# A graph layer's gather and sum: five of ten tiles of each part in two fp32r parts times a pure one-hot

## The diff under test

For every block but the first, tiles 2 to 6 of each part are treated in another way. ScalarE makes `upper_rows`, norm times row rounded to fp32r, and VectorE makes `lower_rows`, the rest. The tile's spread becomes a one-hot without norm in fp32r, and those of tiles 2 and 3, and of 4 and 5, are made by one comparison each, of two broadcast operands. TensorE multiplies both parts by the one-hot in fp32r. The ring of 17 buffers gives way to one of 6 for the other tiles, 3 buffers for pairs of one-hots and 4 for the two parts of the rows.

```diff
-    RING = 11
-    WIDE_FROM, WIDE = 2, 17
+    RING, HOTS, SPLITS = 6, 3, 4
+    SPLIT_ROWS = (2, 3, 4, 5, 6)
+    BATCHES = ((2, 3), (4, 5), (6,))
+    LOWER_ROW_LAG = 4
...
+            def lower_row(n):                                   # VectorE
...
+                dve.wait_ge(upper_rows_made, order_of[n] + 1)
+                dve.scalar_tensor_tensor(out=lower_rows[:, slot, :], in0=rows[:, step.row, :],
+                                         scalar=meta[:, b % SLOTS, 3, step.row:step.row + 1],
+                                         in1=upper_rows[:, slot, :].bitcast(F32),
+                                         op0=ALU.mult, op1=ALU.subtract).then_inc(lower_rows_made, 1)
...
-                        dve.tensor_scalar(spread_at(n)[:, 0:width], iota[:, 0:width],
-                                          key[:, b % SLOTS, step.column:step.column + 1],
-                                          meta[:, b % SLOTS, 3, step.row:step.row + 1],
-                                          ALU.is_equal, ALU.mult).then_inc(spreads_made, 1)
+                        if is_split[n]:
...
+                            if m == 0:
+                                dve.tensor_tensor(hot[:, k % HOTS, 0:many, 0:width],
+                                                  iota[:, 0:width].unsqueeze(1).broadcast_to([P, many, width]),
+                                                  key[:, b % SLOTS, step.column:step.column + many].unsqueeze(
+                                                      2).broadcast_to([P, many, width]),
+                                                  ALU.is_equal).then_inc(spreads_made, many)
+                        else:
...
+                    lower_row(n - LOWER_ROW_LAG)
...
+            def upper_row(n):                                   # ScalarE
...
+                act.wait_ge(*arrival(b, step.row))
+                split_left(act, n)
+                act.activation(upper_rows[:, order_of[n] % SPLITS, :], rows[:, step.row, :], ACT.Copy,
+                               scale=meta[:, b % SLOTS, 3, step.row:step.row + 1]).then_inc(upper_rows_made, 1)
...
                         pe.wait_ge(spreads_made, n + 1)         # TensorE
-                        if step.row not in arrived:
+                        if is_split[n]:
+                            pe.wait_ge(lower_rows_made, order_of[n] + 1)
+                        elif step.row not in arrived:
...
-                                ins = pe.matmul(
-                                    ps_a[:, g % OPEN, h, (begin - zero) * R:(stop - zero) * R],
-                                    rows[:, step.row, h * P:(h + 1) * P],
-                                    spread_at(n)[:, (begin - step.first) * R:(stop - step.first) * R],
-                                    start=opens[part] == n, stop=False, skip_group_check=True)
+                                left = ([half[:, order_of[n] % SPLITS, :] for half in (upper_rows, lower_rows)]
+                                        if is_split[n] else [rows[:, step.row, :]])
+                                for k, row in enumerate(left):
+                                    ins = pe.matmul(
+                                        ps_a[:, g % OPEN, h, (begin - zero) * R:(stop - zero) * R],
+                                        row[:, h * P:(h + 1) * P],
+                                        spread_at(n)[:, (begin - step.first) * R:(stop - step.first) * R],
+                                        start=opens[part] == n and k == 0, stop=False, skip_group_check=True)
```

More of the change, by code:

```diff
@@ L152, in build, with last_user_of @@
     ends_before = [sum(1 for end in ends if end < n) for n in range(len(flat))]
[L154 to L160, removed]
+    is_split = [b > 0 and step.row % PT in SPLIT_ROWS for b, step in flat]
+    split_steps = [n for n in range(len(flat)) if is_split[n]]
+    plain_steps = [n for n in range(len(flat)) if not is_split[n]]
+    order_of = {n: k for steps in (split_steps, plain_steps) for k, n in enumerate(steps)}
+    batch_starts = [n for n in split_steps if flat[n][1].row % PT in [batch[0] for batch in BATCHES]]
+    batch_of = {}
+    for k, n in enumerate(batch_starts):
+        for m, _ in enumerate(next(batch for batch in BATCHES if batch[0] == flat[n][1].row % PT)):
+            if n + m < len(flat) and is_split[n + m] and flat[n + m][0] == flat[n][0]:
+                batch_of[n + m] = (k, m)
+    def last_user_of(n):
+        if not is_split[n]:
+            return plain_steps[order_of[n] - RING] if order_of[n] >= RING else -1
+        k = batch_of[n][0] - HOTS
+        return max([m for m in batch_of if batch_of[m][0] == k]) if k >= 0 else -1
+    last_user = [last_user_of(n) for n in range(len(flat))]
+    hot_width = max((step.end - step.first) * R for n, (b, step) in enumerate(flat) if is_split[n])
+    hot_width = -(-hot_width // 16) * 16
     EVAC_LAG = 4
@@ L223, in build @@
         sample = sb("sample", [P, SC])
-        below = sb("below", [P, SC, BOUNDS])
         hit_row = sb("hit_row", [P, 2])
@@ L259, in build @@
         spread = sb("spread", [P, RING, WMAX])
+        hot = sb("hot", [P, HOTS, 2, hot_width], F32R)
+        upper_rows = sb("upper_rows", [P, SPLITS, F], F32R)
+        lower_rows = sb("lower_rows", [P, SPLITS, F], F32R)
         xr = sb("xr", [P, F])
@@ L269, in build @@
         flag_i = sb("flag_i", [1, 1], I32)
-        w_raw = sb("w_raw", [P, 2, KH, F])
         w_parts = sbf("w_parts", [P, R, KH, 2, F], F32R)
         a_hi = sbf("a_hi", [P, 2, KH, R, SB], F32R)
-        a_lo = sbf("a_lo", [P, 2, KH, R, SB], F32R)
+        a_lo_even = sbf("a_lo_even", [P, KH, R, SB], F32R)
+        early = ExitStack()
+        below = early.enter_context(nc.sbuf_tensor("below", [P, SC, BOUNDS], F32))
+        w_raw = early.enter_context(nc.sbuf_tensor("w_raw", [P, 2, KH, F], F32))
+        early.close()
+        a_lo_odd = sbf("a_lo_odd", [P, KH, R, SB], F32R)
+        a_lo = (a_lo_even, a_lo_odd)
         fast.close()
@@ L312, in build, with split_left @@
                                              for n in range(2 * SROW, 2 * SROW + 3 * BOUNDS, BOUNDS))
[L313 to L316, removed]
         def spread_at(n):
[L320 to L325, removed]
+            if is_split[n]:
+                return hot[:, batch_of[n][0] % HOTS, batch_of[n][1], :]
+            return spread[:, order_of[n] % RING, :]
+        def split_left(eng, n):
+            if order_of[n] >= SPLITS:
+                eng.wait_ge(tiles_summed, signals(split_steps[order_of[n] - SPLITS]))
         hit_cmp = z_rows.rearrange("p n f -> p (n f)")[:, 0:2 * SROW].rearrange("p (q e) -> p q e", q=2)
@@ L406, in build @@
         a_lower_made = sem("a_lower_made")
+        upper_rows_made = sem("upper_rows_made")
+        lower_rows_made = sem("lower_rows_made")
         rows_in = [sem(f"rows_in{n}") for n in range(GROUPS * SURE // 2)]
@@ L756, in lower_part @@
                     at_g = slice(g * GN, g * GN + nodes)
-                    dve.tensor_tensor(a_lo[:, b % 2, h, :, at_g],
+                    dve.tensor_tensor(a_lo[b % 2][:, h, :, at_g],
                                       ps_a[:, g % OPEN, h, 0:nodes * R].rearrange("p (n r) -> p r n", r=R),
@@ L760, in lower_part @@
                                           a_lower_made, 1)
+            def lower_row(n):
+                if not 0 <= n < len(flat) or not is_split[n]:
+                    return
+                b, step = flat[n]
+                slot = order_of[n] % SPLITS
+                dve.wait_ge(upper_rows_made, order_of[n] + 1)
[3 more added lines that the diff above has]
+                                         op0=ALU.mult, op1=ALU.subtract).then_inc(lower_rows_made, 1)
             def tile_block(b, sums, products, rows_):
@@ L787, in tile_block @@
                         width = (step.end - step.first) * R
-                        if last_user[n] >= 0:
+                        if last_user[n] >= 0 and not (is_split[n] and batch_of[n][1]):
                             dve.wait_ge(tiles_summed, signals(last_user[n]))
-                        dve.tensor_scalar(spread_at(n)[:, 0:width], iota[:, 0:width],
-                                          key[:, b % SLOTS, step.column:step.column + 1],
-                                          meta[:, b % SLOTS, 3, step.row:step.row + 1],
-                                          ALU.is_equal, ALU.mult).then_inc(spreads_made, 1)
+                        if is_split[n]:
+                            k, m = batch_of[n]
+                            many = sum(1 for other in batch_of if batch_of[other][0] == k)
+                            width = max((flat[n + a][1].end - flat[n + a][1].first) * R for a in range(many)) if m == 0 else 0
+                            if m == 0:
[5 more added lines that the diff above has]
+                        else:
+                            dve.tensor_scalar(spread_at(n)[:, 0:width], iota[:, 0:width],
```

(14 more changed lines are left out.)

## The program it belongs to

```python
transformed = jnp.einsum('ni,rio->rno', h, weight)
msg = transformed[rel_type, src] * norm
out = jax.ops.segment_sum(msg, dst, num_segments=h.shape[0])
x = _layernorm(x + out, axis=-1)
```

## The kernel as it stood

| what | value |
|---|---|
| median of 3 runs | 2056.02 us (2055.22 to 2057.16) |
| profiled execution: time, span | 2061.66 us, 2059.9 us |
| PE busy, PEld busy | 1947.5 us (95%), 1813.9 us (88%) |
| DVE, ACT, POOL busy | 1227.1 (60%), 268.6 (13%), 1540.8 us (75%) |
| mean granted PE clock | 0.993 |

### One profiled run, no edit

One profiled execution on the slowest core, in us unless ns is written; L12 is line 12 of the kernel. 1 busy time (PEld: TensorE's weight loads), 2 busy tenths in 40 slices (PEclk: granted clock), 3 DMA queues, 4 the chain that ended last, 5 costly groups with the idle time before them and its releaser, 6 DMA issues. The chain is left out here.

```text
span 2059.9 us, 33329 instructions
## 1 busy us (share of the span) xinstructions
PE 1947.5 (95%) x11962; PEld 1813.9 (88%) x11962; DVE 1227.1 (60%) x3388; ACT 268.6 (13%) x557; POOL 1540.8 (75%) x1649
## 2 busy tenths in 40 slices
PE   5899999999999999999999999998999999999998
PEld 4899999889888988998889888898998889889887
DVE  5766666565655565656565656565565656565653
ACT  1211111111111111111111111111111111111110
POOL 7777777777777777777777777777777777777774
PEclk8999999999999999999999999999999999999999
DMA  6534334333433343434443434344333434343332
GB/s 204 149 113 117 114 112 117 113 114 113 118 113 113 112 117 112 114 112 118 113 114 112 117 113 114 112 113 117 113 113 113 118 113 114 112 117 113 111 110 72
DMA packets 107712, 238.97 MB, mean 116 GB/s; under 512 B 31226, under 2 KB 55642, under 8 KB 107482
## 3 DMA queue, kind: packets, MB, share of 16 engines
q0 software_dynamic: 77760, 212.43, 36.1%
q1 hardware_dynamic: 29342, 21.02, 3.5%
q10 hardware_dynamic: 440, 3.32, 0.4%
HBM read 230.23 MB, written 9.72 MB: 116 GB/s over the span
## 5 line engine op out<-in xcount | busy, mean ns | idle before, releaser
L560 POOL DMA_INDIRECT rows<-in_x,idx x1614 | 1532.6, 950 | 492.1 <-issue 357.3
L988 PE MATMUL ps_a<-spread,rows 128*128 128x96 f32 (+7 forms) x5700 | 1062.5, 320 | 67.2 <-DMA rows<-in_x,idx 24.2
L988 PEld LDWEIGHTS ps_a<-spread,rows 128*128 128x128 f32 x5700 | 870.9, 192 | 144.1 <-issue 42.4
L947 PE MATMUL ps_z<-w_parts,a_hi 128*128 128x512 f32 x1568 | 808.1, 517 | 1.0 <-DVE a_lo L757 1.0
L757 DVE TENSOR_TENSOR a_lo<-ps_a,a_hi 128x512 fp32r<-128x512 f32 x392 | 251.6, 684 | 734.6 <-ACT a_hi L862 734.6
L791 DVE TENSOR_SCALAR spread<-ps_i,key,meta 128x192 f32<-128x192 f32 (+8 forms) x1290 | 517.4, 463 | 4.5 <-PE ps_a L988 4.5
L949 PE MATMUL ps_z<-w_parts,a_lo 128*128 128x256 f32 x1568 | 439.4, 280 | 0.0
L862 ACT ACTIVATE a_hi<-ps_a 128x512 fp32r<-128x512 f32 x392 | 212.5, 594 | 1604.5 <-PE ps_a L988 1604.4
L947 PEld LDWEIGHTS ps_z<-w_parts,a_hi 128*128 128x128 f32 x1568 | 298.8, 191 | 5.0 <-DVE a_lo L757 1.1
L949 PEld LDWEIGHTS ps_z<-w_parts,a_lo 128*128 128x128 f32 x1568 | 298.8, 191 | 1.8
L988 PE MATMUL ps_a<-w_raw,rows 128*128 128x208 f32 (+7 forms) x1452 | 271.7, 318 | 15.8 <-DMA rows<-in_x,idx 7.7
(11 more groups left out here) (75 smaller groups left out, 246.7 us busy)
## 6 DMA issues: line engine op xcount, KB each, us to landing
rows<-in_x,idx POOLq DMA_INDIRECT x1614, 2.8
xr<-in_x SPq DMA_DIRECT2D x48, 128.0 KB
out<-z_rows SPq DMA_DIRECT2D x48, 128.0 KB
w_raw<-in_L_gnn_weight SPq DMA_DIRECT2D x16, 256.0 KB, 3.2
raw<-packed SPq DMA_DIRECT2D x192, 20.0 KB
packed<-in_src ACTq DMA_DIRECT2D x1, 805.7 KB, 6.7
packed<-in_dst ACTq DMA_DIRECT2D x1, 805.7 KB, 7.9
packed<-in_edge_type ACTq DMA_DIRECT2D x1, 805.7 KB, 9.6
```

The costliest lines, as they stand in the source:

```text
L560: pool.indirect_dma_start(rows[:, row, :], None, x, bass.IndirectOffsetOnAxis(ap=index, axis=0)).then_inc(arrived, 16)
L947: pe.matmul(zk, a_hi[:, ak, h, r, :], w_parts[:, r, h, :, :].rearrange("p a f -> p (a f)"), start=n == 0, stop=False, skip_group_check=True)
L988: ins = pe.matmul(ps_a[:, g % OPEN, h, (begin - zero) * R:(stop - zero) * R], rows[:, step.row, h * P:(h + 1) * P], spread_at(n)[:, (begin ...
```

## A guess before measuring

The prediction took POOL's gathers to bind the kernel. From 2056 us it took 2.5 us off for the tail and added 33 us for delayed gathers: about 2086 us, range 2050 to 2135.

## Timing with the edit

The kernel now needs 1.2% more time.

The changed kernel takes 2081.25 us (median of 6 runs, 2079.82 to 2086.73) against 2056.34 us before (6 runs on the same chip): a ratio of 1.0125, 95% interval 1.0112 to 1.0139, so it is slower by 25 us. The profiled execution has a span of 2082.7 us against 2059.9 us, 22.8 us more.

A forecast was written before the change was run, and what follows sets the result against it.

The forecast's parts named there:

- POOL sets the pace, not TensorE at 95%: Whole kernel: POOL's 1,614 gathers, 0.95 us each with 0.30 us between, bind; TensorE, 95% busy in the sums, does not.
- Four narrow fp32r matmuls take 0.44 us or less instead of 0.70 us, and this is worth next to nothing here: TensorE's sums: each 208-column step gets lighter, about 250 us over some 957 steps, but off the binding chain.
- the fear that narrow fp32r matmuls cost as much as f32 ones: TensorE's sums: if fp32r matmuls under 256 columns cost that much each, TensorE would bind, the time far above the range.
- The subtraction delays a gather when they meet, about 0.035 us per operation, 33 us in all: VectorE against POOL: some 957 added subtractions of two SBUF operands, 0.4 us each, lengthen gathers through a shared port's lock.
- The tail behind the last gather shrinks by 2.5 us: Last sums, in the 25 us behind the last gather: gain of about 2.5 us at most, as last rows must land.
- The strongest way to the other side: VectorE's added operations follow the landing of rows, so they miss the gathers' sensitive instant: 2053 us; no separate chance given.

## Review

### Why the prediction was right

The prediction was 2086 us, slower, in a range of 2050 to 2135 us; 2081.25 us was measured. The main cause of the outcome: the new subtraction on VectorE, which makes the lower part of the rows, reads two operands from SBUF and holds up POOL's gathers, which bind the kernel. It raised the mean gather from 950 to 965 ns, 24.7 us over 1,614 gathers, of a loss of 25 us (1.2%). With one of its operands read from PSUM and all else left as it was, the changed kernel took 2057.99 us, against 2057.39 us for the kernel before on the same chip.

- *POOL sets the pace, not TensorE at 95%.* Right. With TensorE 141 us less busy in the changed kernel the last gather started 24.6 us later, not sooner, and with the gathers undisturbed (one operand from PSUM) TensorE at 1794.0 instead of 1947.5 us of busy time left the time at a ratio of 1.0001. In the page before, a busy share of 95% belonged to an engine that ran at POOL's heels.
- *Four narrow fp32r matmuls take 0.44 us or less instead of 0.70 us, and this is worth next to nothing here.* Right. The timeline of the changed kernel has such a step of TensorE, 208 columns wide, ahead of a product:

```profile
1010.84 0.26 PE L1048 MATMUL ps_a<-hot,upper_rows 128*128 128x208 f32 x1
1010.94 0.27 PE L1048 MATMUL ps_a<-hot,lower_rows 128*128 128x208 f32 x1
1011.05 0.27 PE L1048 MATMUL ps_a<-hot,upper_rows 128*128 128x208 f32 x1
1011.16 0.27 PE L1048 MATMUL ps_a<-hot,lower_rows 128*128 128x208 f32 x1
1011.27 0.41 PE L1002 MATMUL ps_z<-w_parts,a_hi 128*128 128x512 f32 x1
```

  From start to start it is 1011.27 - 1010.84 = 0.43 us. So the fear that narrow fp32r matmuls cost as much as f32 ones is answered too. The saving became waiting: 234.0 us of TensorE's idle time ends with the lower rows, which wait for ScalarE, which waits 1106.4 us for gathers.
- *The subtraction delays a gather when they meet, about 0.035 us per operation, 33 us in all.* The mechanism was right; the term was somewhat too large: 25.0 us over 958 operations is 0.026 us each. It was a third, by guess, of what sixteen wider subtractions in the first 75 us cost on average, and that reading was short: the prediction counted four lengthened gathers and 1.6 us, the trace has five and 1.9 us. The gather that it calls under way in fact began 0.10 us after the subtraction. In the changed kernel one gather in eight was held, for 0.13 us. That 33 came so near to 25 is in part luck: the same number of such operations, added alone to the kernel before, cost 62 us. The Trainium skill (SBUF — State Buffer, section "Who interferes with whom") says that a VectorE instruction with two SBUF inputs contends with a GpSimd instruction that reads SBUF. The runs agree: 62 us between two kernels that differ in whether one operand lies in SBUF or in PSUM. For the exclusive lock over whole instructions, which the section on the two separate sides states, the traces agree on VectorE's side only: a gather was held until about 0.13 us before the operation's end, at 0.48 us of length as at 0.69 us. On POOL's side they do not: where a `lower_rows` started in the middle of a gather (one in the changed kernel at 1213.33 us, inside a gather from 1212.76 to 1213.84 us), it took its usual 0.48 us, so neither waited for the other.
- *The tail behind the last gather shrinks by 2.5 us.* Not shown. It shrank by 1.8 us (25.4 to 23.6 us) in the profiled executions, but with the subtraction added alone and one operand in PSUM, and so with TensorE's sums unchanged, it was 23.5 us too; and in the time it can't be told from nothing.
- *The strongest way to the other side: the operations keep step with the gathers and miss the moment.* It did not come about, but the moment does matter: of the 62 us that the same number of such operations cost when added alone, 38.4 us fell on gathers that started within 0.075 us of an operation's start (245 gathers, 110 of them held), against 1.5 us in the changed kernel (41 gathers, 5 held). That is read from the two traces; no run shifted the moment by itself, and why a larger share was held in one kernel than in the other is open.

The granted TensorE clock, of which 1.0 is the upper of its two levels (2.4 GHz) and 0.5 the lower (1.2 GHz), fell from a mean of 0.993 to 0.942 in the changed kernel, in which TensorE waits more. It is no cause: with one operand from PSUM it was 0.944, and the time that of before.

### What to carry to other kernels

Before lightening the engine with the highest busy share, look for one that never waits: POOL's 75% with a constant 0.30 us between gathers was the bound, and TensorE's 95% was not. While GpSimd issues indirect gathers back to back, count VectorE operations with two SBUF operands, like these subtractions, as a cost to them, even if nothing waits for them and VectorE has room. One operand from PSUM removed the cost in both kernels in which it was tried, with a constant there; no run has ScalarE write `upper_rows` itself to PSUM. The cost depends on when the operations start relative to the gathers: the same number of them cost 25 us in one kernel and 62 us in another, so a price measured in one kernel can be off by more than a factor of two in the next.

### What the runs showed of the hardware that was not expected

- A gather is sensitive only around its start. A 128x256 subtraction of 0.48 us delays a gather that starts 0.075 to 0.325 us after it (179 of 180), holding it until some 0.35 us after the subtraction's start; one that starts 0.1 to 0.6 us after the gather's start delays nothing (none of 322 gathers in the changed kernel). A wider one did so once in the kernel before, where a gather at 29.89 us took 1.61 us and the subtraction of 0.67 us started at 30.00 us.
- An operation that starts together with the gather, from 0.025 us before to 0.085 us after its start, delays it in some cases and not in others: 85 of 216 with the operation added alone to the kernel before, none of 28 in the changed kernel.
- At the upper clock, fp32r matmuls of 208, 224 and 240 columns in the changed kernel start 0.11 us apart (medians), those of 256 columns 0.12 us: narrowing them from 240 to 208 columns brought nothing. The records of f32 matmuls of 96 columns also start 0.11 us apart. Each of these matmuls has a weight load of its own; that the loads set this pace is not shown.
